# New static orders of five engines, TensorE fillers among the late sums, and a halved last multiplication in a Mamba and expert kernel

## The diff under test

Four of the five tables get new numbers, and with them a new order of TensorE, VectorE, GpSimd and the loads. The loads of the tail weights go ahead of chunk 0's store of B and C, and several `down` loads ahead of `b 7`. On ScalarE the table stays, but chunk 1's silus come after decay 8 (before: after decay 7), and its softplus after decay 12 (before: after decay 10). TensorE gets six idle matmuls behind each of chunk 0's sums 9 to 14; they add zeros to `ps_y`. The last pair's product `hm` is made in two halves, and the last matmuls wait for each half.

```diff
--- before.py
+++ after.py
@@ -26,19 +26,19 @@
 
 
 
-PE_AT = {"c 2": -39.3, "conv 1": -39.2, "c 3": -38.4, "z 1": -38, "x_proj 1": -37.2, "c 4": -37, "dt_proj 1": -34.1,
-         "c 5": -32.3, "c 6": -31.7, "c 7": -30, "c 8": -28.2, "c 9": -7.1, "c 10": -7, "c 11": -6.8, "c 12": 3.7,
-         "c 13": 5.6, "c 14": 8.4, "c 15": 8.8, "sum_chain": 11.4, "sum 12": 11.44, "sum 13": 12, "sum 14": 12.2,
-         "sum 15": 12.5, "out_proj": 12.7, "turn_h": 14, "ffn1 0": 14.3, "ffn1 1": 14.5, "ffn1 2": 14.6,
-         "ffn1 3": 14.61, "ffn2 0": 14.67, "ffn2 1": 14.699, "ffn2 2": 14.7, "ffn2 3": 14.701, "turn_x": 15.7,
-         "turn_y": 19}
-DVE_AT = {"split_bc 1": -36.1, "dt_x 1": -33.7, "scan 0": -7.7, "scan 1": -7.05, "read 0": -7, "read 1": -6.999,
-          "scan 2": -6.9, "read 2": -5.1, "scan 3": -4.3, "read 3": -2.2, "scan 4": -0.7, "scan 5": -0.4,
-          "read 4": 0.7, "read 5": 0.9, "scan 6": 1.55, "scan 7": 1.8, "read 6": 1.9, "scan 8": 2, "read 7": 2.9,
-          "read 8": 2.94, "scan 9": 3.6, "scan 10": 3.64, "scan 11": 4.85, "read 9": 4.9, "read 10": 5,
-          "scan 12": 5.1, "read 11": 6, "scan 13": 7.99, "read 12": 8, "read 13": 8.4, "scan 14": 10,
-          "read 14": 10.15, "scan 15": 10.2, "read 15": 10.2, "gate 0": 10.3, "gate 1": 10.6, "norm2": 11,
-          "norm2_end": 12, "norm3": 13.6, "norm3_end": 14.5, "split_x": 15.4, "norm4": 23.8, "norm4_end": 26.5}
+PE_AT = {"conv 1": -40, "c 2": -39.6, "c 3": -38.5, "z 1": -37, "x_proj 1": -36.8, "c 4": -34.5, "dt_proj 1": -34.3,
+         "c 5": -33.7, "c 6": -31, "c 7": -27.6, "c 8": -26, "c 9": -7.4, "c 10": -7, "c 11": -6.8, "c 12": 3.4,
+         "c 13": 5.8, "c 14": 9.7, "sum_chain": 10.8, "c 15": 10.837, "sum 12": 10.84, "sum 13": 11.6,
+         "sum 14": 11.601, "sum 15": 12, "out_proj": 12.7, "turn_h": 14, "ffn1 0": 14.1, "ffn1 1": 14.5,
+         "ffn1 2": 14.55, "ffn1 3": 14.6, "ffn2 0": 14.65, "ffn2 1": 14.7, "ffn2 2": 14.701, "ffn2 3": 14.702,
+         "turn_x": 15.7, "turn_y": 21.5}
+DVE_AT = {"split_bc 1": -36.2, "dt_x 1": -35, "scan 0": -8.4, "read 0": -8.1, "scan 1": -7.3, "scan 2": -6.22,
+          "read 1": -6.203, "read 2": -6.2, "scan 3": -5, "read 3": -4, "scan 4": -1.1, "scan 5": 0, "read 4": 0.99,
+          "read 5": 1, "scan 6": 1.39, "scan 7": 1.4, "read 6": 1.7, "read 7": 2.6, "scan 8": 2.9, "scan 9": 3.6,
+          "scan 10": 4.5, "read 8": 5, "scan 11": 5.29, "read 9": 5.3, "read 10": 6, "scan 12": 6.1, "scan 13": 7,
+          "read 11": 7.4, "read 12": 8, "read 13": 8.4, "scan 14": 9, "read 14": 9.5, "scan 15": 9.54,
+          "read 15": 10.5, "gate 0": 10.8, "gate 1": 11.9, "norm2": 12, "norm2_end": 12.1, "norm3": 13,
+          "norm3_end": 14.7, "split_x": 15.4, "norm4": 22.9, "norm4_end": 24.7}
 ACT_AT = {"split_hi 0": -37.5, "copy_in 1": -36.5, "split_hi 1": -34.5, "scale_x": -29.5, "aside 2": -26.5,
           "aside 3": -25.5, "aside 4": -24.5, "aside 5": -24.4, "split_hi 3": -24.3, "aside 6": -22.5,
           "aside 7": -22.49, "aside 8": -22.48, "aside 9": -22.47, "aside 10": -22.46, "aside 11": -22.45,
@@ -49,22 +49,26 @@
           "split_down 1": 10, "split_down 2": 11, "split_down 3": 12, "turned_h": 13, "relu 0": 13.6, "relu 1": 13.7,
           "relu 2": 14.8, "relu 3": 14.9, "high_x": 15.5, "split_down 4": 15.7, "split_down 5": 16,
           "split_down 6": 17, "take_sum": 17.1, "split_down 7": 18}
-POOL_AT = {"w 1": -57.5, "w 2": -56, "w 3": -52, "w 4": -51.3, "w 5": -50.2, "w 6": -50.1, "w 7": -49, "w 8": -47.4,
-           "w 9": -43.5, "w 10": -43.24, "split_lo 0": -43.2, "w 11": -43.03, "w 12": -43.0002, "split_lo 1": -42.45,
-           "w 13": -41, "w 14": -25.2, "w 15": -15.5, "split_lo 2": -15.3, "w 16": -15, "add_bias": -14.6,
-           "w 17": -14.57, "w 18": -12.1, "w 19": -11, "w 20": -8, "rsqrt 1 0": -7.74, "w 21": -7.02,
-           "split_lo 3": -7, "add 0": -6.6, "w 22": -6.41, "rsqrt 2 0": -6.3, "add 1": -6.2, "add 2": -2.7,
-           "w 23": -2.67, "w 24": -2, "add 3": 0, "w 25": 0.9, "w 26": 0.93, "w 27": 1.5, "add 4": 1.59, "add 5": 2,
-           "split_lo 4": 2.1, "w 28": 3, "add 6": 3.4, "add 7": 3.56, "add 8": 4.4, "add 9": 5.4, "w 29": 5.5,
-           "split_lo 5": 5.6, "split_lo 6": 5.7, "add 10": 5.74, "add 11": 5.9, "w 30": 7, "split_down 0": 7.0196,
-           "w 31": 7.02, "split_down 1": 8, "split_lo 7": 9.9, "split_down 2": 10.3, "split_down 3": 13,
-           "residuals": 13.57, "rsqrt 1 1": 14.96, "rsqrt 2 1": 18, "split_down 4": 19.5, "split_down 5": 20,
-           "split_down 6": 21, "split_down 7": 31}
-SP_AT = {"store_bc 0": 1.5, "b 2": 3, "down 0": 3.2, "b 3": 3.4, "down 1": 3.5, "down 2": 3.8, "down 3": 3.85,
-         "b 4": 5.9, "b 5": 6.8, "b 6": 7.6, "store_bc 1": 7.99, "expert 3": 8, "b 7": 8.1, "tail_weights": 8.2,
-         "b 8": 9.57, "b 9": 9.7, "down 4": 9.9, "b 10": 11, "b 11": 14.9, "down 5": 15, "down 6": 15.1,
-         "expert 4": 19.5, "b 12": 24.5, "down 7": 24.55, "b 13": 24.7, "b 14": 24.9, "expert 5": 28,
-         "expert 6": 33.8, "expert 7": 37.4, "b 15": 39.5}
+POOL_AT = {"w 1": -62.5, "w 2": -61, "w 3": -56.3, "w 4": -52.5, "w 5": -52.499, "w 6": -52.498, "w 7": -52.1,
+           "split_lo 0": -51, "w 8": -50.5, "w 9": -47.3, "w 10": -45, "w 11": -41.23, "w 12": -41.2,
+           "add_bias": -40.6, "w 13": -40.2, "w 14": -38, "w 15": -26.1, "w 16": -16.7, "w 17": -15.6, "w 18": -15.1,
+           "split_lo 1": -15, "w 19": -13.3, "w 20": -12.5, "w 21": -10.1, "w 22": -7.4, "rsqrt 1 0": -7.2,
+           "split_lo 2": -7.1, "add 0": -7.099, "split_lo 3": -6.5, "rsqrt 2 0": -4.2, "w 23": -4, "add 1": -3.71,
+           "w 24": -3.6, "add 2": -3.4, "w 25": -3.2, "add 3": -0.62, "add 4": -0.61, "w 26": -0.6, "add 5": 0,
+           "add 6": 0.1, "split_lo 4": 2.4, "w 27": 2.5, "add 7": 2.52, "w 28": 2.8, "add 8": 3, "split_lo 5": 3.1,
+           "w 29": 3.2, "add 9": 3.4, "add 10": 3.9, "w 30": 6, "add 11": 6.6, "split_down 0": 6.8, "w 31": 6.9,
+           "split_lo 6": 8.57, "split_down 1": 10.9, "split_lo 7": 10.93, "split_down 2": 11.4, "split_down 3": 12.7,
+           "residuals": 14.7, "rsqrt 1 1": 17.7, "rsqrt 2 1": 20.4, "split_down 4": 23, "split_down 5": 26.8,
+           "split_down 6": 30, "split_down 7": 40}
+SP_AT = {"tail_weights": 0.6, "store_bc 0": 0.9, "b 2": 1.4, "b 3": 3, "down 0": 3.9, "b 4": 4.3, "b 5": 6.57,
+         "b 6": 6.58, "down 1": 6.581, "down 2": 7, "expert 3": 8.8, "down 3": 8.9, "down 4": 9, "down 5": 9.2,
+         "b 7": 9.8, "store_bc 1": 11.3, "down 6": 12, "b 8": 12.1, "b 9": 12.18, "b 10": 12.2, "b 11": 16,
+         "b 12": 16.2, "down 7": 28.7, "b 13": 28.8, "expert 4": 29.78, "expert 5": 29.8, "expert 6": 29.84,
+         "b 14": 32.8, "expert 7": 44.3, "b 15": 49.9}
+
+
+
+SILUS, SOFTPLUS = 9, 13
 
 
 def placed(table, start, end):
@@ -340,10 +344,10 @@
                     last = nc.tensor.transpose(dst[:, blk(j)], src[:, blk(j)], ident[:, :])
                 last.then_inc(turned[k], 1)
 
-            def wake(times, dst):
+            def wake(times, dst, into=False):
 
                 for _ in range(times):
-                    mm(dst[:, 0:256], idle[:, 0:P], idle[:, :], start=True, stop=True)
+                    mm(dst[:, 0:256], idle[:, 0:P], idle[:, :], start=not into, stop=not into)
 
             def turn1(c, dst):
                 pe.wait_ge(ln_done[0], c + 1)
@@ -523,6 +527,8 @@
                 e, half = divmod(p, 2)
                 pe.wait_ge(wd_loaded[e], DMA)
                 for i in range(2):
+                    if p == PAIRS - 1:
+                        pe.wait_ge(hm_ready, PAIRS + p + 1 + i)
                     for j in range(NJ):
                         last = mm(dst[:, blk(j)], hm[:, p % 2, i * L + j * P:i * L + (j + 1) * P],
                                   w_down[:, e, blk(2 * half + i)], start=(p == PAIRS - 2 and i == 0 and j == 0),
@@ -593,6 +599,8 @@
             for n in range(NS):
                 sum_y(n)
                 beside(n - 40, n - 39)
+                if n in range(9, NS - 1):
+                    wake(6, ps_y, True)
 
             pe.wait_ge(tailw_loaded, 3 * DMA)
             pe.wait_ge(scanned, NS - 1)
@@ -795,7 +803,7 @@
                     if name == "take_sum":
                         take_sum(0)
 
-            for n in range(2, 8):
+            for n in range(2, SILUS):
                 direct(n)
                 beside(n - 40, n - 39)
             nc.scalar.preload_act_table_set("silu_and_others")
@@ -803,14 +811,16 @@
                 silu_x(1, t, ps_f[:, tile(t)])
             beside(-22, -21)
             silu_z(1)
-            nc.scalar.preload_act_table_set("exp_and_others")
-            for n in range(8, 11):
+            beside(-21, -20)
+            if SILUS < SOFTPLUS:
+                nc.scalar.preload_act_table_set("exp_and_others")
+            for n in range(SILUS, SOFTPLUS):
                 direct(n)
                 beside(n - 40, n - 39)
             nc.scalar.preload_act_table_set("softplus")
```

(10 more changed lines are left out.)

## The computation

```python
def block(x):                                   # x: (16, 256, 128)
    xi, z = split(layernorm(x, g1, b1) @ in_proj_w.T)            # 256 channels each
    xc = silu(causal_conv(xi, conv_w) + conv_b)                  # 4 taps
    dt, B, C = split(xc @ x_proj_w.T)
    dt = softplus(dt @ dt_proj_w.T + dt_proj_b)
    for t in positions:                                          # 16 states n per channel
        h = exp(dt[t] * -exp(A_log)) * h + dt[t] * B[t] * xc[t]
        y[t] = sum_over_n(h * C[t])
    x1 = x + ((y + D * xc) * silu(z)) @ out_proj_w.T
    return x1 + relu(layernorm(x1, g2, b2) @ w1.T + b1f) @ w2.T + b2f
x = layernorm(x + block(x))
x = layernorm(x + sum(silu(x @ Wg[e]) * (x @ Wu[e]) @ Wd[e] for e in range(8)))
```

## Baseline

| what | value |
|---|---|
| median of 3 runs | 163.5 us (162.49 to 163.64) |
| profiled execution | 161.72 us; span of its slowest core 159.9 us |
| spans of the 8 cores | 157.0 to 159.9 us |
| granted TensorE clock of the cores | 0.953 to 0.971 |
| TensorE matmuls | 140.6 us, 88% of the span |
| VectorE | 110.9 us, 69% |
| ScalarE | 100.9 us, 63% |
| GpSimd | 93.8 us, 59% |

### One profiled run, no edit

One profiled execution on the slowest core, in us unless ns is written; L12 is line 12 of the kernel. 1 busy time (PEld: TensorE's weight loads), 2 busy tenths in 40 slices (PEclk: granted clock), 3 DMA queues, 4 the chain that ended last, 5 costly groups with the idle time before them and its releaser, 6 DMA issues.

```text
span 159.9 us, 2662 instructions; the slowest of 8 cores (157.0 to 159.9 us)
## 1 busy us (share of the span) xinstructions
PE 140.6 (88%) x872; PEld 116.3 (73%) x872; DVE 110.9 (69%) x194; ACT 100.9 (63%) x194; POOL 93.8 (59%) x90
## 2 busy tenths in 40 slices
PE   7695489897589999978999999999789999999970
PEld 5473357553334979867989986789679999999970
DVE  1486899895997794699999738560647556776631
ACT  4787999799999848665576652025365655555510
POOL 4310659899689995999999999950234500200002
PEclk9999978999858999999999999999978999999998
DMA  5891689209998677200052000000000000001001
GB/s 87 202 284 37 54 231 210 104 13 165 255 237 212 131 178 192 106 0 0 0 157 46 2 0 4 0 0 0 0 4 0 0 0 0 4 0 37 0 2 33
DMA packets 11506, 11.94 MB, mean 75 GB/s; under 512 B 1213, under 2 KB 7397, under 8 KB 11493
## 3 DMA queue, kind: packets, MB, share of 16 engines
q1 hardware_dynamic: 11205, 11.68, 30.9%
q10 hardware_dynamic: 288, 0.09, 0.3%
HBM read 11.45 MB, written 0.33 MB: 74 GB/s over the span
## 4 chain that ended last, share of the span: by engine, by line
PE 43%; POOL 20%; DVE 12%; issue 10%; DMA 6%; ACT 4%; SPq 1%; POOLq 1%; DVEq 0%; ACTq 0%
POOL slots L1104 5%; POOL w_lo L1129 5%; DMA b_rep<-bc_dram 4%; POOL chain L1113 4%; PE ps_d L477 4%; PE ps_d L473 4%; PE ps_f L368 3%; PE ps_d L474 3%; POOL wd_lo L1135 3%; PE ps_y L423 3%; PE ps_f L514 3%; PE ps_f L513 3%; PE ps_f L512 3%; DVE xn L854 2%; DVE slots L922 2%
## 5 line engine op out<-in xcount | busy, mean ns | idle before, releaser
L1104 POOL TENSOR_TENSOR slots<-u,b_rep 128x512 f32<-128x512 f32 x31 | 39.0, 1276 | 13.3 <-DVE b_rep L915 8.4
L922 DVE TENSOR_TENSOR_SCAN slots<-ps_d,slots 128x512 f32<-128x512 f32 (+1 forms) x33 | 38.0, 1178 | 5.1 <-ACT ps_d L678 2.2
L473 PE MATMUL ps_d<-x_hi,w_lo 128*128 128x256 f32 x84 | 25.2, 300 | 2.3 <-DVE hm L982 1.1
L1086 POOL TENSOR_SCALAR ve<-mv 128x2 f32<-128x2 f32 x8 | 1.7, 218 | 41.1 <-DVE mv L848 41.1
L732 ACT ACTIVATE sg<-ps_d 128x512 f32<-128x512 f32 x21 | 12.5, 594 | 19.7 <-PE ps_d L477 19.7
L477 PE MATMUL ps_d<-x_lo,w_hi 128*128 128x256 f32 x84 | 23.7, 282 | 0.0
L474 PE MATMUL ps_d<-x_hi,w_hi 128*128 128x256 f32 x84 | 23.5, 280 | 0.0
L423 PE MATMUL ps_y<-slots,ident 128*128 128x512 f32 x30 | 17.7, 692 | 3.8 <-DVE slots L931 3.8
L982 DVE TENSOR_TENSOR hm<-sg,ps_d 128x512 f32<-128x512 f32 x21 | 14.3, 681 | 7.8 <-PE ps_d L477 6.4
L1129 POOL TENSOR_TENSOR w_lo<-w_stage,w_hi 128x1024 fp32r<-128x1024 f32 x8 | 18.9, 2373 | 0.0
L473 PEld LDWEIGHTS ps_d<-x_hi,w_lo 128*128 128x128 f32 x84 | 16.0, 191 | 3.7 <-issue 2.7
(11 more groups left out here) (171 smaller groups left out, 339.8 us busy)
## 6 DMA issues: line engine op xcount, KB each, us to landing
b_rep<-bc_dram SPq DMA_DIRECT2D x14, 256.0 KB, 7.2
w_stage<-wg SPq DMA_DIRECT2D x8, 256.0 KB, 5.4
w_stage<-wu SPq DMA_DIRECT2D x8, 256.0 KB, 7.4
w_down<-wd SPq DMA_DIRECT2D x8, 256.0 KB, 8.1
w_sb<-w SPq DMA_DIRECT2D x2, 256.0 KB, 7.2
xf<-x SPq DMA_DIRECT2D x2, 128.0 KB, 3.9
win_sb<-win SPq DMA_DIRECT2D x1, 256.0 KB, 4.7
out<-xn SPq DMA_DIRECT2D x2, 128.0 KB, 1.9
```

Of the source, the lines that this page charges most:

```text
L473: mm(dst[:, tile(i)], w_lo[:, e, part, f], x_hi[:, c, :], start=True, stop=False)
L922: nc.vector.tensor_tensor_scan(slot(g)[:, at], decay(g)[:, at], slot(g)[:, at], 0.0, ALU.mult, ALU.add).then_inc(scanned, 1)
L1104: tt(both(slot(g)), both(u[:, c, :]), twice(b_rep[:, q % B_RING, tile(g % 2)]), ALU.mult).then_inc(w_ready, 1)
```

## A guess before measuring

VectorE was taken to bound the kernel until the first gate near 52 us, TensorE later. Terms -1.75, -0.2 and -0.7 summed to -2.65 us, of which 2.0 was kept: 161.5 us, between 158.7 and 164.6.

## Measured

New time over old: 1.0087, so slower.

The changed kernel took 164.59 us in the median of 20 runs (162.85 to 165.80), the kernel before 163.57 us in the median of 20 (161.08 to 165.18). The ratio is 1.0087, 95% interval 1.0047 to 1.0126: slower by 0.9%. The execution that was profiled took 163.22 us, less than the median, and the span of its slowest core (core 2) is 161.4 us. In one execution the cores differ by up to 6 us.

What follows compares the result with a forecast made beforehand.

Steps and rivals of the forecast that it cites:

- VectorE's wait of 1.75 us for a decay goes away, and 1.75 us are gained: From 20 to 40 us: two more decays ahead of chunk 1's softplus remove a scan's wait for its decay, -1.75 us.
- The fillers (idle matmuls that keep TensorE's clock up) gain 0.2 us: At chunk 0's last sums: idle matmuls can raise TensorE's clock, but VectorE sets the pace there, -0.2 us.
- The scan ahead of the second norm costs nothing: At chunk 0's second norm: one scan of 1.22 us put ahead leaves the gap behind the norm, about 0.
- The new orders ease the change of chunks by 0.7 us: Where chunk 1 changes over: the new order of GpSimd and loads may ease idle time and low clock, -0.7 us.
- The halves of the last multiplication bring nothing: At the kernel's end: no gain, as TensorE's last group starts only when the multiplication is over.
- The rival: Experts' start: loads ahead of B delay GpSimd and rsqrt, TensorE stalls; 3.5 us lost, 2 gained, 165.0 us; slower by over 1%: 0.18.

## Looking back

### Why the prediction was wrong

161.5 us was forecast, faster by 1.2%; measured were 164.59 us, slower by 0.9% in the compared runs. The time lies just inside the forecast's range (158.7 to 164.6), but the kernel moved the other way.

**The main cause of the slowdown is the place of three w_down loads.** They are the experts' down-projection weights, of 256 KB each. The new order of the loads puts them, 768 KB, with an expert's weights and a B load, just ahead of chunk 1's 32 KB store of B and C, for whose completion the program waits before it issues chunk 1's B loads. The issue of the next load came 1.5 us after that of the store in the kernel before and 3.2 to 5.2 us after it in the changed one. GpSimd takes its work in a fixed order: it waited for B, and the rsqrt of the second norm (the one ahead of the feed-forward layer) stood behind its products. With the three loads alone moved behind the first B loads, the next issue came after 1.5 us again, rsqrt followed the statistics within 0.1 us on all eight cores, and the ratio to the kernel before went from 1.0087 (1.0047 to 1.0126) to 0.9939 (0.9908 to 0.9970). The step of the forecast that failed is this one: in its sum the new order of the loads stood only as part of a gain of 0.7 us, and its cost ahead of the second norm stood nowhere; undone, it gave 1.5% back. The store's late completion fits what the Trainium skill, DMA: Bandwidth & Descriptors, section Queues, rings and completion order, says: on a DMA engine a completion signal lands only after every earlier write of that engine, so a small store issued behind big loads can be reported late.

How this reached the end of the kernel: in an execution of the changed kernel with only idle matmuls added much later, rsqrt came 2.1 to 3.3 us after its statistics on four of eight cores. TensorE stood still for it (3.2 us on one of them), and on exactly these four its granted clock then fell to half for a while: 17.6 to 18.9 us from the first gate to the experts' input, against 14.3 to 14.5 us on the other four. The slowest core sets the time. The changed kernel's own profile, of an execution of 163.22 us, caught none of this (at most 0.9 us late), so one profile would have hidden the main cause. Over the profiles of four kernels with the loads in that place, 15 of 32 cores were more than 1 us late; with the loads moved, none of 16. The kernel before had one such core of eight, at 2.7 us. Why it strikes some cores and not others is open.

Step by step:

- *VectorE's wait of 1.75 us for a decay goes away, and 1.75 us are gained.* The wait did go away, but the gain was not had. At the first gate the change on ScalarE, made alone, brought 1.34 us (first scan to gate 33.62 to 32.28 us). In the whole change only 0.80 us were left at the last product with C, as VectorE has new waits for TensorE ahead of it, among them one of 0.9 to 1.15 us on six of eight cores for the rows of C. The rest fails behind the gate: GpSimd already reached rsqrt 0.6 us after the statistics on five of eight cores in the kernel before, so it had next to no slack. With ScalarE's part alone rsqrt came 2.7 us late or more on every core, the stretch from the gate to the experts' input took 16.04 instead of 14.39 us at full clock, and the kernel was at 0.9966 (0.9929 to 1.0003). A gain on VectorE is worth only what GpSimd, the second engine on the way to the norm, lets through.
- *The fillers (idle matmuls that keep TensorE's clock up) gain 0.2 us.* The clock rose as forecast, from 0.66 to 1.00 on the cores where it was low, but the sign was wrong: six fillers stood ahead of the last sum, and on all eight cores the first gate came 1.93 us after the last product with C instead of 0.79 us, which took back the 0.80 us gained before it. Taken out alone, they gave the mean core (the mean span of the eight cores) only 0.12 us, and the ratio was 1.0033 (0.9987 to 1.0078), while GpSimd was 1.5 to 4.9 us late on four cores.
- *The scan ahead of the second norm costs nothing.* Held: from the gate to the experts' input 14.3 us, against 14.4, wherever GpSimd was in time.
- *The new orders ease the change of chunks by 0.7 us.* Wrong sign: 50.92 instead of 50.42 us from chunk 0's to chunk 1's experts' input. One product of the feed-forward layer, put directly behind the transposition, made TensorE wait 0.66 us for ScalarE; with it put back, that wait was gone, one of 0.22 us stood at a later product, the stretch took 50.66 us and the ratio was 1.0003 (0.9954 to 1.0053). On two of eight cores the same stretch took 52.3 us, as the clock fell to half for a while near 75 us; none of 24 cores did that with the old orders, and the cause of it stays open.
- *The halves of the last multiplication bring nothing.* Held: both are done at 154.32 us, TensorE comes at 155.54 us.
- *The rival, B loads behind other loads, GpSimd waiting, rsqrt behind it, 165.0 us.* This is what happened in mechanism, with one link more exact: the B loads waited for a store's completion, which the loads held up. That the time is near 165.0 us is in part luck: the rival had 3.5 us lost and 2 gained, and the runs have 1.5% (about 2.4 us) lost by the loads' place, 0.8% by the fillers and the feed-forward product, and 1.4% gained. Slower by over 1% had got a chance of 0.18. The forecast did not count how many bytes the new order puts ahead of the store. Whether the tail weights, which the rival named too, cost anything was not tried.

The half clock near 117 us was a suspect and explains about 0.3 us of the difference. Five of eight cores had it after and two of eight before, but 12 idle matmuls in TensorE's two waits took it away in both kernels: the mean core gained 0.86 us in the changed one, which went to 0.9980 (0.9942 to 1.0018), and 0.60 us in the kernel before, which went to 0.9919 (0.9881 to 0.9957). Both had been losing to it.

With three parts undone together (loads, fillers, feed-forward product) the kernel ran at 0.9855 (0.9821 to 0.9890). So the rest of the change, with ScalarE's part, is worth about 1.4%, and the three parts cost about 2.3% (1.0087 over 0.9855; each ratio is good to 0.4%). Of this the loads are the largest single part, 1.5% when moved alone; the other two together are 0.8% on top. By the mean core both steps are 1.2 us.

### What to carry to other kernels

Before a wait is booked as gained, look up for every engine that meets the path behind it how long its last piece of work there had been done; GpSimd, 0.6 us late before the change, let nothing of a 1.3 us head start through. In a list of loads, find the transfer for whose completion the issuing engine waits, and keep big loads that have time behind it and behind what it releases. Idle matmuls pay only where TensorE really waits: the same kind of filler cost 1.1 us at the gate ahead of a sum that was due, and gained 0.6 to 0.9 us in the mean core in two real gaps. And what a part costs depends on what else is late: two parts that gave the mean core 0.12 and 0.38 us when undone one by one gave it 1.2 us together once the loads were out of the way.

### What the runs showed of the hardware

- A 32 KB store was reported done late when about 1.5 MB of loads (six of 256 KB) had been issued in the 6 us before it, the last 1.5 to 3.0 us before: the next issue came 3.2 to 5.2 us later. With three of these loads moved behind it, 768 KB still ahead and the last 3.1 to 4.7 us before, it was 1.5 us on all eight cores (1.5 to 2.4 us in the kernel with three parts undone). With no load issued in the 6.8 us before it, in the order of the kernel before, it was 1.5 us on all eight cores of one profile, and 1.5 us on six, 2.2 and 3.5 us on two of another.
- Two waits of TensorE of 0.85 and 0.68 us, 1.1 us apart, were followed by a stretch at the lower of its two clock levels, 1.2 instead of 2.4 GHz, on five of eight cores; matmuls that came every 0.12 us came every 0.21 us there, and the core lost 1.6 us. With the waits filled none of the 16 cores of two kernels showed it.
